# No gather behind the sends: ten expert pairs through DRAM, six on TensorE

**Profiler page.** How to read it: one execution, slowest core, us unless ns; L and a number is a source line. 1 busy time by engine, 2 the same in 40 slices (tenths; PEclk the granted TensorE clock), 3 DMA queues, 4 the chain that set the end, 5 groups by cost and what they waited for, 6 DMA issues and landing times.

```text
span 160.1 us, 3528 instructions
## 1 busy us (share of the span) xinstructions
PE 137.9 (86%) x1267; PEld 92.3 (58%) x1267; DVE 102.0 (64%) x345; ACT 66.1 (41%) x147; POOL 57.3 (36%) x86
## 2 busy tenths in 40 slices
PE   6769996999999888888889888789999997689880
PEld 6766563566776566665555466544444455466670
DVE  0059958767888988995899996133221352199971
ACT  0336859284555593623572212134444441121200
POOL 7872904422444000025000153774777772000000
PEclk9978999999999999999999999999999999999999
DMA  4999999999999999800475000442332318980006
GB/s 102 178 254 386 385 333 303 311 304 296 304 302 313 304 314 327 293 10 6 115 194 158 0 4 0 101 101 72 89 100 72 91 67 260 376 353 0 0 0 229
DMA packets 36150, 29.64 MB, mean 185 GB/s; under 512 B 4534, under 2 KB 34522, under 8 KB 36134
## 3 DMA queue, kind: packets, MB, share of 16 engines
q1 hardware_dynamic: 32136, 25.37, 53.6%
q0 software_dynamic: 1200, 3.00, 7.2%
q10 hardware_dynamic: 2798, 1.06, 3.4%
HBM read 22.14 MB, written 7.63 MB: 186 GB/s over the span
## 4 chain that ended last, share of the span: by engine, by line
PE 32%; DVE 28%; issue 13%; DMA 11%; ACT 6%; POOL 6%; POOLq 1%; ACTq 0%; DVEq 0%
PE bank L521 26%; PE bank L524 7%; DMA slot_room<-token_rows,token 7%; DMA attn_room<-in_ctx 5%; POOL parts L500 3%; POOL slot_room L488 3%; DVE w_sb L1468 3%; ACT pT_room L935 2%; DVE onehot L1442 2%; DVE w_sb L1469 2%; DVE kroom L1346 2%; DVE best L1288 1%; DVE ob_lo L1460 1%; DVE rowmax L1223 1%; DVE score L1282 1%
## 5 line engine op out<-in xcount | busy, mean ns | idle before, releaser
L462 POOL TENSOR_TENSOR kroom<-kT,rowmask 128x448 f32<-128x448 f32 x16 | 14.6, 932 | 18.2 <-PE bank L521 15.5
L488 POOL DMA_INDIRECT slot_room<-token_rows,token x16 | 16.8, 1048 | 8.7 <-issue 4.6
L521 PE MATMUL bank<-w_sb,kroom 128*64 128x256 f32 x128 | 17.4, 391 | 1.3 <-ACT kroom L935 1.0
L1447 DVE TENSOR_TENSOR ctxT_room<-ctxT_room,bank 128x128 f32<-128x128 f32 x16 | 4.6, 287 | 18.2 <-ACT ctxT_room L1103 18.1
L521 PE MATMUL bank<-ob_hi,onehot 128*128 128x256 f32 x49 | 12.7, 296 | 0.3 <-DVE onehot L1442 0.3
L521 PE MATMUL bank<-hT,kT 128*128 128x448 f32 x32 | 12.9, 546 | 0.0
L935 ACT ACTIVATE pT_room<-bank 128x512 f32<-128x512 f32 x16 | 8.7, 593 | 9.8 <-PE bank L524 9.7
L1223 DVE TENSOR_REDUCE rowmax<-bank 128x8 f32<-128x448 f32 x16 | 9.4, 619 | 4.2 <-PE bank L521 4.2
L521 PE MATMUL bank<-ob_lo,onehot 128*128 128x256 f32 x49 | 12.0, 282 | 0.0
L483 POOL TENSOR_TENSOR kroom<-eoh,entry_split 128x256 bf16<-128x256 bf16 x8 | 5.2, 674 | 18.3 <-DVE eoh L1312 15.4
L521 PEld LDWEIGHTS bank<-w_sb,kroom 128*64 128x64 f32 x128 | 8.0, 136 | 6.2 <-issue 3.2
(11 more groups left out here) (160 smaller groups left out, 283.4 us busy)
## 6 DMA issues: line engine op xcount, KB each, us to landing
w_sb<-in_L_ffn_w SPq DMA_DIRECT2D x32, 256.0 KB, 5.4
w_sb<-in_L_ffn_w SPq DMA_DIRECT2D x8, 512.0 KB, 6.4
parts<-rows SPq DMA_DIRECT2D x1, 3584.0 KB, 16.2
w_sb<-parts SPq DMA_DIRECT2D x3, 1024.0 KB, 8.6
x_dram<-x_sb SPq DMA_DIRECT2D x4, 224.0 KB
token_rows<-rows SPq DMA_DIRECT2D x4, 224.0 KB
probs_room<-x_dram SPq DMA_DIRECT2D x1, 896.0 KB, 6.8
x_sb<-in_x SPq DMA_DIRECT2D x2, 256.0 KB
```

The source lines that it names most:

```text
L462: pool.tensor_tensor(sbv(kblk[:, t % 2, c, :], "p (b h k) -> p b h k", b=2, h=HPR), src.unsqueeze(2).to_broadcast([P, 2, HPR, S]), rowmask ...
L488: pool.indirect_dma_start(out=gathered[:, i, :], out_offset=None, in_=token_rows, in_offset=bass.IndirectOffsetOnAxis(ap=token[:, i:i + 1] ...
L521: return nc.tensor.matmul(out_, lhsT, rhs, start=start, stop=stop, **kw)
L1447: nc.vector.tensor_tensor(hid[:, i % 2, :], hid[:, i % 2, :], bank[UP_BANK][:, F:2 * F], ALU.mult).then_inc(hid_ready, 1)
```

**Timings so far.**

- time, median of 3 runs: 161.62 us (161.01 to 165.26)
- the profiled execution: 161.84 us, span 160.1 us
- busy PE / DVE / ACT / POOL: 137.9 / 102.0 / 66.1 / 57.3 us
- granted TensorE clock: 0.989 of full speed
- chain that ended last: PE 32%, DVE 28%, issue 13%, DMA 11%
- gathers (`slot_room<-token_rows`): 16, median 3.1 us from issue to landing
- sends (`parts<-kT`): 9, median 2.5 us
- reads of `parts`: three of 1,024 KB, median 8.6 us; one of 512 KB, 11.4 us

**Reference program.**

```python
x = x + tanh(g_xattn) * attention(layernorm(x), ctx)       # 16 sequences x 56 tokens x 256, 16 heads, causal
h = layernorm(x)
topk_idx, topk_w = gate(h)                                  # 4 of 32 experts for each of 896 tokens
buf = zeros((32, CAP, 256)).at[flat_e, slot].set(repeat(h, 4))
ob  = (silu(buf @ w1) * (buf @ w3)) @ w2                     # every expert on its own slots
y   = (ob[flat_e, slot] * topk_w).sum(1)                     # back to tokens
shared = silu(h @ shared_gate) * (h @ shared_up) @ shared_down
x = x + tanh(g_ffn) * (y + shared)
```

**Patch.** Ten pairs instead of nine are sent, nine gathers instead of eight come first, and no gather is held back: gathers 9 to 15 each follow a send, and sends 7 to 9 come last. TensorE combines six pairs instead of seven. Beside that, the last two transposes of h for the queries (`h` 2 and 3) are filled and copied before the second half of the values (`v` 1); the Wkv load moves from ScalarE's queue to the head of SyncE's; and the shared expert's products are split by gate and up part, so that the up parts of the first and the last stand later.

```diff
@@ -271,9 +271,8 @@
         NWAIT = 1
         NIDENT, NEPS = 2, 3
         NCONST = 25
-        NSENT = 9
-        AHEAD = 8
-        HELD = 2
+        NSENT = 10
+        AHEAD = 9
         COH_STEP = 2
         PARTS = [(0, 2), (2, 4), (4, 6), (6, NC)]
 
@@ -281,11 +280,11 @@
         PRE = [(("ctx",), "act", 1), (("wkv",), "dve", 0), (("k", 0, 0), "act", 2), (("k", 0, 1), "act", 3),
                (("k", 1, 0), "dve", 4), (("k", 1, 1), "dve", 5), (("wq",), "act", 6), (("h", 0), "dve", 1),
                (("h", 1), "dve", 4), (("v", 0, 0), "act", 7), (("v", 0, 1), "act", 0), (("q", 0, 0), "dve", 5),
-               (("q", 0, 1), "dve", 6), (("wout",), "dve", 7), (("gate",), "act", 4), (("v", 1, 0), "dve", 2),
-               (("v", 1, 1), "act", 3), (("h", 2), "act", 4), (("h", 3), "act", 5), (("q", 1, 0), "dve", 4),
+               (("q", 0, 1), "dve", 6), (("wout",), "dve", 7), (("gate",), "act", 4), (("h", 2), "act", 4),
+               (("h", 3), "act", 5), (("v", 1, 0), "dve", 2), (("v", 1, 1), "act", 3), (("q", 1, 0), "dve", 4),
                (("q", 1, 1), "dve", 5)]
         JOBS = [job for job, _, _ in PRE]
-        LATE = JOBS.index(("v", 1, 0))
+        LATE = JOBS.index(("h", 2))
         LAST = len(PRE) - 1
 
         def wait_pre(eng, n):
@@ -346,6 +345,7 @@
 
         @block.sync
         def _(sp):
+            sp.dma_start(wkv_sb[:, :, 0, :], wkv.rearrange("(c p) l -> p c l", p=P)).then_inc(wkv_in, 16)
             x_v = x.rearrange("(t two) s c -> (two s) t c", two=2)
             for half in range(2):
                 t0, t1 = half * NT // 2, (half + 1) * NT // 2
@@ -509,10 +509,8 @@
                 gather(i)
             for i in range(NSENT):
                 send(i)
-                if AHEAD + i < NPAIR - HELD:
+                if AHEAD + i < NPAIR:
                     gather(AHEAD + i)
-            for i in range(NPAIR - HELD, NPAIR):
-                gather(i)
 
 
         @block.tensor
@@ -828,25 +826,26 @@
                 if first:
                     transpose_h2(0, 3)
                     logits(0, 0, MAXR)
-            shared_up(0)
+            shared_up(0, (0,))
             transpose_attn(NT - 1)
             out_projection(NT - 1)
             positions(0)
             transpose_h2(1, 0)
             transpose_h2(1, 1)
             logits(1, 0, 2)
-            shared_up(1, (0,))
+            shared_up(0, (1,))
             transpose_h2(1, 2)
             transpose_h2(1, 3)
             logits(1, 2, MAXR)
-            shared_up(1, (1,))
+            shared_up(1)
             shared_up(2)
             entries(0)
             base_counts()
             clear_acc(0)
             clear_acc(1)
-            shared_up(3)
+            shared_up(3, (0,))
             positions(1)
+            shared_up(3, (1,))
             for t in range(3):
                 shared_down(t)
             entries(1)
@@ -926,7 +925,6 @@
             ctx_v = ctx.rearrange("(t two) s c -> two s t c", two=2)
             for two in range(2):
                 act.dma_start(ctx_sb[two * BP:(two + 1) * BP, :, :], ctx_v[two, 0:BP]).then_inc(ctx_in, 16)
-            act.dma_start(wkv_sb[:, :, 0, :], wkv.rearrange("(c p) l -> p c l", p=P)).then_inc(wkv_in, 16)
             act.dma_start(g_sb[:, 0:1], g_xattn.partition_broadcast(P)).then_inc(g_in, 16)
             act.dma_start(g_sb[:, 1:2], g_ffn.partition_broadcast(P)).then_inc(g_in, 16)
             act.dma_start(wq_sb, wq.rearrange("(c p) n -> p c n", p=P)).then_inc(wq_in, 16)
@@ -971,7 +969,7 @@
             guess_rstd(1, NT // 2, NT, 2)
             copy_mine(JOBS.index(("wq",)), JOBS.index(("v", 0, 1)))
             normalise_half(1)
-            copy_mine(JOBS.index(("gate",)), JOBS.index(("h", 3)))
+            copy_mine(JOBS.index(("gate",)), JOBS.index(("v", 1, 1)))
 
             def normalise_x1(n):
```

**After the run.** Run time went down by 2.9%.

The changed kernel takes 156.68 us (median of 4 runs, 156.38 to 156.76). The kernel before has a median of 162.59 us in the same comparison (161.01 to 165.26). Runs over 1.5% above the fastest of their kernel count as slow and are left out of the ratio, here 163.57 and 165.26 us, so that it compares the changed kernel with the other two runs before, 161.01 and 161.62 us. The ratio is 0.9709, 95% interval 0.967 to 0.9748: faster by 2.9%. In the two profiles the span falls from 160.1 to 154.8 us, by 5.3 us.

A forecast was written before the change was run, and what follows sets the result against it. The prediction took VectorE's four additions of stored rows, started late by the last gather, to set the end. Gains of 2.5 + 1.2 + 0.4 = 4.1 us, taken as 3.9 off 161.6, gave 157.7 us, range 155.9 to 159.9.

The forecast's parts named there:

- the stage at the end: Four additions of stored rows on VectorE: the first starts 2.5 us sooner, no longer waiting for the last gathered rows.
- the query products: Before attention, TensorE idled 1.42 us for transposed queries copied behind the values; turning the order gives back 1.2 us.
- the split: Half of the shared product's 3.17 us leaves the way to the last residual; at most 0.8 us back, 0.4 kept.
- the Wkv load: At the kernel's start: moving this load to the other queue frees nothing that waits, so no gain was counted.
- the gathers behind the sends: Before the additions: last gather, issued behind nine sends beside the 3.5 MB read, costs VectorE 6.52 us; that wait goes.
- how far the tenth send puts off the read: Ten sends end one GpSimd slot of about 2.7 us later; read begins near 134.5 and lands at 139.0 us.
- what limits the stage behind it: From the first addition to the span's end VectorE is the limit, and the same work takes 18.6 us.
- one combination less on TensorE: Near the end: TensorE combining one pair less is off the path, so no gain was counted.
- The extra load ahead of x: At the start, part of the feared slower outcome of 162.5 us: costs 0.6 us; chance of slower 0.03.

**Why the prediction was right, and which step of it missed.**

The forecast was 157.7 us, within 155.9 to 159.9, faster by over 2%. The kernel took 156.68 us, a ratio of 0.971 (0.967 to 0.975). Direction and range held. The terms of the sum, 2.5 us for the stage at the end, 1.2 for the query products and 0.4 for the split, measure 1.9 (2.2, less 0.3 behind it), 1.3 and 0.9 in the two profiles, and a term put at nothing, the Wkv load, measures 1.2. So the forecast came out as near as it did partly because one term was too large and two too small.

**The main cause.** No single wait carries the gain; four separate changes do, each shown by putting it back alone into the changed kernel. With the Wkv load back behind the context the kernel took 158.5 us (+1.8, its longest run left out; the other three spread by 1.7); with the old gather and send order 158.3 (+1.6); with the old order of the first fills 158.1 (+1.4); with the shared products unsplit 157.5 (+0.8). The four sum to 5.6 us, against 4.6 to 5.7 between the medians of the kernel before (161.3 to 162.4 in the three comparisons, its longest runs left out) and 156.68. So nothing beyond them is needed; with this scatter of the kernel before, that two of them share up to a microsecond is not excluded.

**Right: the gathers behind the sends.** The forecast said that the last gather lands late because it is issued behind all sends and beside the 3.5 MB read of the sent rows. With only the gather and send order put back, its rows were there 7.3 us after issue. With the read also made to wait for it, after 3.3 us, issued just as late. So it is the read beside it that makes the gather late, and not its late issue. The Trainium skill's page "DMA: Bandwidth & Descriptors", section "Queues, rings and completion order", says that each DMA engine takes turns between the queue rows that it has work for, a packet at a time. By that rule a small gather beside a big read waits for packets of the read on each engine; the 7.3 beside 3.3 us agree with it, but the turns themselves are not seen in any run here.

**Right: how far the tenth send puts off the read; wrong: what limits the stage behind it.** The forecast had the last send end 2.7 us later and the first addition start 2.5 us sooner, the earlier gains set aside. With the earlier 3.3 us set aside the profiles show the last send 2.65 us later and the first addition 2.2 us sooner: the read took 4.8 us to VectorE's first addition, for the 4.5 forecast. Behind it the forecast kept VectorE as the limit for 18.6 us and called one combination less on TensorE off the path. Measured were 18.9 us, and the chain that ended last ran over TensorE from 138.34 to 149.34 us. With one pair less to combine TensorE had run dry and idled for 2.15 us; from 140 to 143 us it was granted 0.50 of its clock, 1.2 instead of 2.4 GHz. The clock goes with the 0.3 us: the profile with the Wkv load put back has the same ten sends and 2.17 us of idle time, but a clock of 1.00 and 18.6 us, and the two other profiles with ten sends have the low clock and 18.9. With nine sends and no gather held the kernel took 155.25 us, and TensorE, with the fourteen more products of some 1.7 us, had neither the idle time nor the low clock. So freeing the gathers is worth 3.0 us, and the tenth send costs 1.4: 1.0 by the later read and 0.3 behind it in the profiles. The pair taken off TensorE bought nothing.

**Right: the query products.** The forecast took 1.2 us of a 1.42 us wait. The wait is gone in the profile, and its return alone cost 1.4 us.

**Mis-sized: the split of the shared product.** At most 0.8 us was to come back, and half was written off because the second half of the last product stands ahead of the table's entries. None of it was lost: from the last residual to the table's reduction the profiles show 21.0 us both before (76.12 to 97.14) and after (72.75 to 93.80), and unsplit the kernel took 0.8 us more.

**Wrong: that the move of the Wkv load frees nothing that waits.** The forecast put this term at nothing and gave no reason. The profile before has two waits there, 3.70 us of ScalarE for Wkv and 2.18 us of TensorE for the context. With the load at the head of SyncE's queue ScalarE took Wkv at 5.2 instead of 9.7 us, TensorE the context at 7.9 instead of 9.3 us, and the first scores began 1.2 us sooner. TensorE was granted a clock of 1.00 from 8 to 13 us, for 0.67 in the kernel before, where it had waited. Put back alone, the load brought the wait (2.69 us), the clock (0.66) and some 1.8 us back. In the profiles it is the late context and not the clock that carries this: it came 1.7 us later than in the changed kernel, and from TensorE's first product on it to the first scores it was 12.6 us, for 12.5. The size is uncertain: one of its runs took 156.99 us, 0.3 more than the changed kernel. Why the context, whose own queue and place did not change, lands 1.4 us sooner was not isolated: TensorE began with it at 7.7 to 8.4 us in the six profiles with Wkv on SyncE's queue and at 9.3 and 9.6 us in the two with it on ScalarE's. The extra load ahead of x, feared for 0.6 us, made x 0.4 us later (VectorE took it at 8.26 instead of 7.85 us). It did not undo the gain but bounds it: the chain to the first scores began with the context in the profile before, and begins with x in the changed kernel. In the run whose read waited for the held gathers x was taken 0.7 us later still (8.99), and the first scores came 0.7 us later (21.10 for 20.43).

**What to carry to other kernels.**

Put small transfers that somebody waits for ahead of a bulk read, even when that delays the read by a slot: here two gathers beside it cost 3.0 us. When work is moved from a busy engine to a chain that sets the end (here a tenth send ahead of the read), price it by that chain and not by the engine that is relieved, and ask whether the relieved engine will run dry: here TensorE then idled, lost clock, and became the limit of the last stage. And read the first 10 us as carefully as the loop: a 128 KB load behind another one cost about as much (1.8 us, widely spread) as the old order of gathers and sends (1.6 us).

**What the runs showed of the hardware.**

- A gather of 128 rows by an indirect DMA was there 3.3 us after its issue alone and 7.3 us beside a 3.5 MB read (385 GB/s in all from 131 to 136 us).
- An indirect DMA takes GpSimd a slot of 1.3 us (1.0 busy, 0.3 before it), gather or send alike.
- After idle times of 2.2 to 2.7 us of TensorE early in the kernel, the granted clock from 8 to 13 us was 0.66 to 0.67 of full speed; in the six profiles whose wait was 1.5 us or less it was 1.00.
- Near the end an idle time of 2.15 to 2.42 us was followed by a clock of 0.66 over 5 us in three profiles, and one of 2.17 us by 1.00 in a fourth: an idle time of this length does not always cost the clock.
- With Wkv behind the context on ScalarE's queue the runs of two kernels spread by 1.7 and 2.0 us (longest run left out in the first); with it on SyncE's queue five kernels, the changed one among them, spread by 0.2 to 0.6 us, and a sixth, whose read waited for its gathers, by 1.5. Why was not tried.
